# Toeplitz table stored by lags, gates stored as rows, small sums in PSUM, gate columns moved into the Toeplitz stage, and ScalarE issuing zh's transfers

### Which function is being tuned?

```python
mod = silu(c) @ wmod                       # sa, ca, ga, sb, cb, gb per batch
ga, gb = sign(g) * max(|g|, 0.25)          # the gates
h = layernorm(x) * (1 + ca) + sa           # x: 4 x 2048 x 256
def attn(x):                               # S4D block
    h  = layernorm(x, norm1_w, norm1_b)
    K  = mix @ exp(-(softplus(log_tau) * softplus(log_dt))[:, None] * t)
    x  = x + causal_conv(h, K) + D * h     # along the 2048 tokens
    g  = layernorm(x, norm2_w, norm2_b)
    return x + gelu(g @ fc1_w.T + fc1_b) @ fc2_w.T + fc2_b
x = x + ga * attn(h)
h = layernorm(x) * (1 + cb) + sb
out = x + gb * tanh(h @ W0 @ W1 @ W2 + bias)
```

### What was edited?

Five edits. The table `toep_d` is stored in eight pieces of 8 lags from all 128 partitions, where it was eight pieces of 16 channels from 16 partitions; bytes and packet size are the same. The gates are transposed by TensorE into rows and leave in one transfer with rows of 128 words, where six transfers wrote single words. The sum of the softplus series stands in PSUM, and two of VectorE's small tasks change places with the normalisation of the steps -1 and 0. The gate columns are copied out of PSUM in step 1 and worked out behind the fourth pair of the Toeplitz stage. zh's transfers are issued by ScalarE at the end of its step, where SyncE issued them.

```diff
+        mod_c = tile(ctx, "mod_c", [P, 4, KB, B])
+        gate_r = w_raw[0:len(GATES) * KB * B, WEIGHT_BANKS % RAW_RING, 0:P]
+        series = ps[:, SIDE_BANK, 3 * P:3 * P + 2]
...
             def store_gates():
-                sp.wait_ge(gates_set, 1)
-                with nc.allow_non_contiguous_dma(reason="a few hundred words, once"):
-                    for q in GATES:
-                        for k in range(KB):
-                            dst = bass.AP(tensor=gate_d.tensor, offset=q * C + k * P, ap=[[1, P], [len(GATES) * C, B]])
-                            sp.dma_start(dst, gate_c[:, q, k, :]).then_inc(gates_out, 16)
-            def exchange(k):
-                sp.wait_ge(zh_done, k + 1)
-                ...
+                sp.wait_ge(gate_rows, 1)
+                dst = bass.AP(tensor=gate_d.tensor, offset=0, ap=[[P, len(GATES) * KB], [len(GATES) * C, B], [1, P]])
+                sp.dma_start(dst, gate_r).then_inc(gates_out, 16)
...
-            def store_toep(slot):
+            def store_toep(piece):
+                lags = slice(piece * LAGS, (piece + 1) * LAGS)
                 for k in range(KB):
-                    chans = slice(slot * SLOT_CHANS, (slot + 1) * SLOT_CHANS)
-                    row = kpad[chans, k, :]
-                    src = bass.AP(tensor=row.tensor, offset=row.offset + HALF - 1, ap=[row.ap[0], [-1, HALF], [1, HALF]])
-                    dst = toep_d[:, k * P + chans.start:k * P + chans.stop, :].rearrange("s c t -> c s t")
+                    row = kpad[:, k, :]
+                    src = bass.AP(tensor=row.tensor, offset=row.offset + HALF - 1 - lags.start, ap=[row.ap[0], [-1, LAGS], [1, HALF]])
+                    dst = toep_d[lags, k * P:(k + 1) * P, :].rearrange("s c t -> c s t")
                     sp.dma_start(dst, src).then_inc(k_out, 16)
             sp.wait_ge(k_ready, 1)
-            sp.wait_ge(columns_mm, 1)
             for k in range(G):
-                if k == 3:
-                    store_gates()
-                if k == 5:
-                    sp.wait_ge(wf_split, 1)
-                exchange(k)
+                sp.wait_ge(zh_done, k + 1)
                 if k + 6 < G:
                     load_x(k + 6, k % 2)
...
+                if pair == GATE_PAIR + 1:
+                    store_gates()
... ScalarE
+            def exchange(k):
+                if k == 0:
+                    act.wait_ge(k_ready, 1)
+                    act.wait_ge(columns_mm, 1)
+                if k == 5:
+                    act.wait_ge(wf_split, 1)
+                act.wait_ge(zh_done, k + 1)
+                for rows, q in ((top, 0), (bot, 1)):
+                    for half, tokens in enumerate((top, bot)):
+                        act.dma_start(zh[rows, half, k * B * CH:(k + 1) * B * CH], zr[tokens, k % 2, q, :, :].rearrange("p b c -> p (b c)")) \
+                            .then_inc(zh_in[k % 2], 16)
             def step(t, par):
...
                 if 0 <= t < SIDE_JOBS:
                     side_copy(t)
+                if live(t):
+                    exchange(t)
... VectorE
-            absx, y, den, s, s2, q, pos = (spl[:, i, :] for i in range(7))
+            absx, y, den, s, s2, total, pos = (spl[:, i, :] for i in range(7))
+            q = series
...
             for j in range(LOG1P_TERMS - 1, 0, -1):
                 chain(v.scalar_tensor_tensor(q, q, 1.0 / (2 * j + 1), s2, ALU.add, ALU.mult))
+            rest_of(-1, 1)
             chain(v.scalar_tensor_tensor(q, q, 1.0, s, ALU.add, ALU.mult))
...
-            rest_of(-1, 1)
...
+            rest_of(0, 0)
             v.wait_ge(wz_tr, 1)
             v.tensor_copy(w_z[:, :], side[:, P:2 * P]).then_inc(wz_done, 1)
...
-            rest_of(0, 0)
             step(1, 1)
-            gate_columns()
+            v.wait_ge(columns_mm, 1)
+            v.tensor_copy(mod_c[:, :, :, :], mod_columns).then_inc(columns_out, 1)
             sweep(v, step, **dict(FIRST_STEPS, last=G - 2))
... VectorE, Toeplitz stage
+                if pair == 3:
+                    gate_columns()
                 q = weight_bank_at(pair)
                 if q is not None:
                     v.wait_ge(wt_hi, q + 1)
                     low_part(lows[q], tr[:, q % 2, :], highs[q], wt_lo)
... TensorE, Toeplitz stage
+                if pair == GATE_PAIR:
+                    pe.wait_ge(gates_set, 1)
+                    pe.wait_ge(wt_lo, WEIGHT_BANKS - 1)
+                    pe.transpose(tr[0:len(GATES) * KB * B, WEIGHT_BANKS % 2, 0:P], gate_c[:, :, :, :].rearrange("p q k b -> p (q k b)"),
+                                 ident[:, :]).then_inc(gate_tr, 1)
```

More of the change, by code:

```diff
@@ L60, in adaln_block @@
     SLOT_PAIRS = SLOT_CHANS // BANK_CHANS
+    FC1_BANKS = KB * HID // BANK
+    WEIGHT_BANKS = FC1_BANKS + MB * C // BANK
     HALF_STEP = G * B * CH + 8
     BETWEEN = 7104
+    LAG_PIECES = 8
+    LAGS = HALF // LAG_PIECES
     assert N == HALF and B * C == 2 * BANK and KB == 2 and G % 4 == 0 and 2 * HALF == P
@@ L206, in adaln_block @@
         columns_mm, gate_step, gates_set = sem("columns_mm"), sem("gate_step"), sem("gates_set")
+        columns_out = sem("columns_out")
+        gate_tr, gate_rows = sem("gate_tr"), sem("gate_rows")
         decay_done, mix_tr, mix_step, wz_tr, wz_done, dg_done = (sem("decay_done"), sem("mix_tr"), sem("mix_step"),
@@ L348, in adaln_block @@
         N_SP = LOG1P_TERMS + 9
-        FC1_BANKS = KB * HID // BANK
-        WEIGHT_BANKS = FC1_BANKS + MB * C // BANK
-        assert WEIGHT_BANKS + 2 <= PAIRS
+        GATE_PAIR = WEIGHT_BANKS + 1
+        assert GATE_PAIR + 1 < SLOT_PAIRS * (TOEP_SLOTS - 2)
         def weight_bank_at(pair):
@@ L446, in load_weights @@
                 sp.dma_start(dst, src).then_inc(fc_in[ring], 16)
-            def store_toep(slot):
+            def store_toep(piece):
+                lags = slice(piece * LAGS, (piece + 1) * LAGS)
                 for k in range(KB):
-                    chans = slice(slot * SLOT_CHANS, (slot + 1) * SLOT_CHANS)
-                    row = kpad[chans, k, :]
-                    src = bass.AP(tensor=row.tensor, offset=row.offset + HALF - 1, ap=[row.ap[0], [-1, HALF], [1, HALF]])
-                    dst = toep_d[:, k * P + chans.start:k * P + chans.stop, :].rearrange("s c t -> c s t")
+                    row = kpad[:, k, :]
+                    src = bass.AP(tensor=row.tensor, offset=row.offset + HALF - 1 - lags.start, ap=[row.ap[0], [-1, LAGS], [1, HALF]])
+                    dst = toep_d[lags, k * P:(k + 1) * P, :].rearrange("s c t -> c s t")
                     sp.dma_start(dst, src).then_inc(k_out, 16)
             sp.wait_ge(k_ready, 1)
-            sp.wait_ge(columns_mm, 1)
             for k in range(G):
-                if k == 3:
-                    store_gates()
-                if k == 5:
-                    sp.wait_ge(wf_split, 1)
-                exchange(k)
+                sp.wait_ge(zh_done, k + 1)
                 if k + 6 < G:
                     load_x(k + 6, k % 2)
-                if k < TOEP_SLOTS:
+                if k < LAG_PIECES:
                     store_toep(k)
                 if k == TOEP_FROM:
-                    sp.wait_ge(k_out, 16 * KB * TOEP_SLOTS)
+                    sp.wait_ge(k_out, 16 * KB * LAG_PIECES)
                     sp.wait_ge(side_done, SIDE_JOBS)
@@ L487, in _ @@
                     load_toep(pair // SLOT_PAIRS + SLOTS)
+                if pair == GATE_PAIR + 1:
+                    store_gates()
                 if pair in GATE_AT:
                     sp.wait_ge(conv_mm, 2 * pair + 2)
-                    sp.wait_ge(gates_out, 16 * KB * len(GATES))
+                    sp.wait_ge(gates_out, 16)
                     rows(*GATE_AT[pair], gates_in)
@@ L717, in _ @@
             zh_of(G - 1, 1)
+            exchange(G - 1)
             half_states_of(G - 1, 1)
@@ L723, in _ @@
                 act.copy(dst, tr[:, q % 2, :]).then_inc(wt_hi, 1)
+            act.wait_ge(gate_tr, 1)
+            act.copy(gate_r, tr[0:len(GATES) * KB * B, WEIGHT_BANKS % 2, 0:P]).then_inc(gate_rows, 1)
             act.wait_ge(conv_added, CONV_BANKS)
@@ L911, in _ @@
                 chain(v.scalar_tensor_tensor(q, q, 1.0 / (2 * j + 1), s2, ALU.add, ALU.mult))
+            rest_of(-1, 1)
             chain(v.scalar_tensor_tensor(q, q, 1.0, s, ALU.add, ALU.mult))
             chain(v.tensor_scalar(pos, logs[:, :], 0.0, None, ALU.max))
-            chain(v.scalar_tensor_tensor(q, q, 2.0, pos, ALU.mult, ALU.add))
-            chain(v.scalar_tensor_tensor(nega[:, 0:1], q[:, 0:1], -1.0, q[:, 1:2], ALU.mult, ALU.mult))
-            rest_of(-1, 1)
+            chain(v.scalar_tensor_tensor(total, q, 2.0, pos, ALU.mult, ALU.add))
+            chain(v.scalar_tensor_tensor(nega[:, 0:1], total[:, 0:1], -1.0, total[:, 1:2], ALU.mult, ALU.mult))
             v.wait_ge(mix_tr, 1)
@@ L930, in gate_columns @@
             def gate_columns():
-                v.wait_ge(columns_mm, 1)
```

(14 more changed lines are left out.)

### Where does the old version spend its time?

How to read it: one execution, slowest core, us unless ns; L and a number is a source line. 1 busy time by engine, 2 the same in 40 slices (tenths; PEclk the granted TensorE clock), 3 DMA queues, 4 the chain that set the end, 5 groups by cost and what they waited for, 6 DMA issues and landing times.

```text
span 664.4 us, 11803 instructions
## 1 busy us (share of the span) xinstructions
PE 580.5 (87%) x4377; PEld 515.4 (78%) x4377; DVE 517.0 (78%) x763; ACT 339.2 (51%) x629; POOL 304.4 (46%) x189
## 2 busy tenths in 40 slices
PE   5568168477996999999999999999999999999974
PEld 2546155356894989899899998999989999899973
DVE  6789376588765687888878888788897888888864
ACT  3469276685113434636546355463463644636433
POOL 5679465688784232432424325333253242432432
PEclk8589786899997999999999999999999999999996
DMA  6577977878634000202202012021020210202201
GB/s 205 160 165 122 66 179 150 186 179 196 171 84 127 1 1 1 65 1 64 63 0 63 12 51 63 0 63 33 30 63 0 63 55 8 63 0 65 64 1 63
DMA packets 61704, 48.95 MB, mean 74 GB/s; under 512 B 25445, under 2 KB 56298, under 8 KB 61674
## 3 DMA queue, kind: packets, MB, share of 16 engines
q1 hardware_dynamic: 61362, 48.53, 30.1%
q10 hardware_dynamic: 312, 0.01, 0.0%
HBM read 27.54 MB, written 12.60 MB: 60 GB/s over the span
## 4 chain that ended last, share of the span: by engine, by line
PE 72%; issue 8%; POOL 8%; DVE 8%; ACT 3%; DMA 0%; SPq 0%; POOLq 0%; ACTq 0%; DVEq 0%
PE ps L1126 39%; PE ps L1294 28%; PE ps L1270 4%; POOL z L542 4%; POOL h L558 3%; DVE ps L804 1%; DVE spl L911 1%; PE ps L1231 1%; POOL rstd L552 1%; ACT z L643 1%; DVE ym L849 1%; ACT fT L737 0%; DVE hid_lo L999 0%; DVE bn L804 0%; DVE s L1060 0%
## 5 line engine op out<-in xcount | busy, mean ns | idle before, releaser
L732 ACT ACTIVATE gel<-ps,fc1b_c 128x512 f32<-128x512 f32 x128 | 87.6, 685 | 192.0 <-PE ps L1126 145.6
L1294 PE MATMUL ps<-fc_hi,hid_hi 128*128 128x256 f32 x512 | 146.0, 285 | 0.2 <-DVE hid_lo L999 0.2
L1294 PE MATMUL ps<-fc_hi,hid_lo 128*128 128x256 f32 x512 | 144.9, 283 | 0.0
L1294 PE MATMUL ps<-fc_lo,hid_hi 128*128 128x256 f32 x512 | 144.4, 282 | 0.0
L592 POOL TENSOR_TENSOR xr<-s,xr 128x1024 f32<-128x1024 f32 (+1 forms) x17 | 38.7, 2276 | 184.6 <-DVE s L1062 184.6
L999 DVE TENSOR_TENSOR hid_lo<-gel,hid_hi 128x512 fp32r<-128x512 f32 x128 | 114.1, 891 | 4.4
L1126 PE MATMUL ps<-g_hi,fc_hi 128*128 128x512 f32 x256 | 103.0, 402 | 2.3 <-DVE g_lo L999 2.3
L1126 PE MATMUL ps<-g_lo,fc_hi 128*128 128x512 f32 x256 | 101.5, 397 | 0.0
L1126 PE MATMUL ps<-g_hi,fc_lo 128*128 128x512 f32 x256 | 101.4, 396 | 0.0
L1294 PEld LDWEIGHTS ps<-fc_hi,hid_hi 128*128 128x128 f32 x512 | 96.6, 189 | 4.1 <-DVE hid_lo L999 0.6
L1294 PEld LDWEIGHTS ps<-fc_lo,hid_hi 128*128 128x128 f32 x512 | 96.6, 189 | 3.4
(11 more groups left out here) (144 smaller groups left out, 1184.4 us busy)
## 6 DMA issues: line engine op xcount, KB each, us to landing
h<-in_L_attn_x_dram SPq DMA_DIRECT2D x16, 512.0 KB, 5.0
zh<-zr SPq DMA_DIRECT2D x64, 128.0 KB, 3.2
xr<-in_L_attn_x_dram SPq DMA_DIRECT2D x16, 512.0 KB, 4.6
out_dram<-tb SPq DMA_DIRECT2D x15, 512.0 KB, 3.2
toep_d<-kpad SPq DMA_DIRECT2D x16, 256.0 KB, 8.3
toep<-toep_d SPq DMA_DIRECT2D x16, 256.0 KB, 4.0
w_raw<-in_L_attn_fc_w_dram SPq DMA_DIRECT2D x8, 256.0 KB, 4.3
wm<-in_L_wmod_dram SPq DMA_DIRECT2D x1, 1024.0 KB, 11.7
```

The costliest lines, as they stand in the source:

```text
L732: act.activation(gel[:, m % 2, :], f1[:, m % 2, :], ACT.Gelu, bias=fc1b_c[:, m:m + 1]).then_inc(gelu_done, 1)
L1294: last = pe.matmul(by_batch(acc)[:, b, :], g[:, ring, b * P:(b + 1) * P], w[:, m, :], start=m == 0 and n == 0 and b % 2 == 0, stop=m == MB ...
```

### How fast was the old version?

| what | value |
|---|---|
| median of three runs | 668.59 us (667.89 to 669.79) |
| the profiled execution's own time | 666.1 us |
| its span in the profile | 664.4 us |
| busy in the span: PE, DVE, ACT, POOL | 580.5, 517.0, 339.2, 304.4 us |
| 46 to 75 us: DMA engines' busy share, rate | 0.91, 105 GB/s |
| 89 to 161 us: DMA engines' busy share, rate | 0.77, 171 GB/s |
| 164 to 202 us (Toeplitz stage): PE, DVE, POOL busy | 37.01, 26.55, 31.08 of 38 us |

### What happened to the run time?

The kernel now needs 1.8% more time.

The kernel became slower: 680.35 us (679.4 to 682.2) against 668.91 us, ratio 1.0175 with a 95% interval of 1.0147 to 1.0203. The profiled execution took 682.2 us, its span is 680.5 us; that of before took 666.1 us, so the two traces lie 16 us apart where the medians lie 11.4 apart. (The Toeplitz stage has 16 pairs of banks; the text ahead says 32.)

The account below looks back on a forecast made before the run. ScalarE was taken to pace the early scan steps; the rest changed only by the Toeplitz stage and the entry into it. 668.6 - 4 (start) - 3 (steps) + 3 (gate columns) = 664.6; predicted 665 us, range 656 to 671.

Parts of the forecast that it names:

- that ScalarE paces, and that the issue time lies on its path: Scan steps: ScalarE, busy throughout a 6.49 us step, also issues four transfers and paces early steps at 8.9 us.
- stand of 13 us: Scan steps: ScalarE's 13.16 us wait for zh's transfers, while gates left in four-byte words, goes with the single row-wise store.
- a step as the sum of ScalarE's busy time and 2.4 us of issues: Scan steps: 6.49 us plus four issues of about 0.60; eight at 8.9, four at 8.0, three at 7.4 make 125 us.
- 3 us won in the steps: Scan steps: 125 us where 128 were taken before; the removed stall nearly all paid back as issue time.
- the slower case: Scan steps: ScalarE held in the full transfer queue for one 13.16 us stand, about 678 us; slower had chance 0.19.
- 4 us at the start: Before the first step: softplus sums in PSUM and small VectorE work put after the normalisation win 4 us.
- 3 us for gate columns in the Toeplitz stage: Toeplitz stage: 5.6 us of gate columns in VectorE's queue ahead of a weight split, charged as 3 us lost.

### Why was the prediction wrong?

The forecast was 665 us, range 656 to 671, faster. The time was 680.4, slower.

**The main cause.** ScalarE's issuing of zh's four transfers a step made the kernel slower. With the issuing given back to SyncE and all the rest of the change kept, the kernel took 633.5 us: the one edit cost 47 us, and the others together won 35. In the trace the stretch from the first normalisation into zr to that of the last step is 126.4 us before, 136.9 with the change and 94.2 with SyncE issuing; from there to the first Toeplitz matmul it is 6.5, 11.3 and 6.5. That two queues run side by side is not the cause: with two transfers of four on ScalarE and two on SyncE it took 639.4 us.

**Right in part: that ScalarE paces, and that the issue time lies on its path.** The prediction said that ScalarE's removed stand of 13 us would be paid back as issue time on ScalarE. It was, and more. But ScalarE did not pace alone: in the step from 76.51 to 87.17 us the chain held 5.6 us of VectorE and TensorE. Once the issues were put ahead of the side copy (in which ScalarE takes the result of a few matmuls for weights and tables, TensorE's side job, out of PSUM), the chain held ScalarE's work and issues: 9.4 us a step in the early ones beside the 8.9 forecast, and 8.2 in the next four beside 8.0.

**Wrong, the step that failed: a step as the sum of ScalarE's busy time and 2.4 us of issues.** Fifteen steps were put at 125 us and took 136.9. Two things were missed. First the size: four issues took 2.42 to 2.68 us in the late steps, but 2.6 to 4.1 in most of the early ones, while SyncE's loads and table stores were going out; single issues of a group grew, to 1.47 or 2.11 us, where the prediction took 0.60 for each. Second the place: at the end of the step they stand behind the side copy, which waits for TensorE, which waits for `ym` (VectorE's product with the states), which waits for `st` (ScalarE's copy of the states), and the next `st` waits for the issues. So issue time and TensorE's time add up in one loop of 10 us (66.05 to 136.02 us over seven steps), where 8.9 and then 8.0 were forecast. With the issues moved ahead of the side copy the fifteen steps took 128.8 us and the kernel 672.3: of the 12 us that the steps ran over their forecast, the place is 8, and the remaining 4 go with issues longer than 2.4 us. Of the 47 us that the issuing cost beside SyncE's, the place is the smaller part, 8, and the issue time, which the forecast had in it, the larger: with the issues ahead of the side copy the steps were still 34.6 us longer than with SyncE issuing (128.8 against 94.2), 2.3 a step.

The loop also slowed TensorE. Its granted clock in the steps averaged 0.84 with the change and 0.96 with SyncE issuing, so it stood at the lower of its two levels, 1.2 GHz and not 2.4, for more of the time. It had idled 4.28 us ahead of a y product (TensorE's eight matmuls on `ym`) that then took 3.49 us; with 1.68 us of idling ahead, the same eight matmuls took 1.99. Ten of the thirteen y products that waited for `ym` took 3.1 to 3.8 us in the change, and none with SyncE issuing. An idle stretch was not always followed by the slower level: three products took 1.99 us behind 2.7 to 3.2 us of it. With the issues ahead of the side copy the clock was as low, 0.85, but TensorE had left the chain of waits. How much of the 8 us the low clock makes in the loop of the change is not shown.

**Wrong: 3 us won in the steps.** They lost 10.5. The sum set fifteen steps, 125 us, against 128 us that also hold the normalisation ahead of the first zr; from zr to zr it was 126.4, so 1 us was won by its own terms. What could be won was not seen either: before, with the 13 us stand left out, a step averaged some 7.5 us, and only a few showed the undisturbed 6.5. Stores of the table from 16 partitions held zh's transfers back in SyncE's queue. This was not priced at all, since bytes and packets stayed the same. With SyncE issuing, storing by channels from 16 partitions in place of lags from 128 cost 21.5 us (655.1 against 633.5); SyncE then needed up to 8.0 us for zh's four issues, where it had needed 2.4, and ScalarE stood 22.5 us for zh. The Trainium skill, SBUF — State Buffer, section Door 1, says that a transfer's rate goes by how many of the 16 ports its partitions reach, and that 16 partitions reach four. The runs agree in direction: a store of 256 KB landed in a median of 7.1 us from 16 partitions and 4.8 from 128, in a mixed stream of transfers.

**Right: the stand of 13 us came with the gates' single words.** In the kernel before, SyncE stood 8.63 us over the six transfers of words, and its zh issues of the next two steps took 4.04 and 11.63 us:

```profile
58.08 8.63 SPq L417 DMA_DIRECT2D gate_d<-gate_c  x6
...
74.23 11.63 SPq L424 DMA_DIRECT2D zh<-zr  x4
```

With SyncE issuing, the gates as rows and the table by channels still, the longest wait for zh was 4.2 us. Of what stood in the queue, the words alone were gone; no run puts back the words and nothing else.

**Near by chance: the slower case.** The prediction had the kernel at about 678 us if ScalarE were held for 13.16 us in a full transfer queue. The time came out near that, but not for that reason: ScalarE's longest single issue took 2.17 us, and no zr waited for zh.

**Wrong: 4 us at the start.** The forecast gave 4 us for VectorE's softplus sum in PSUM and the new order. The series in PSUM no longer stalled (its eight operations took 1.57 us, before 5.49), but four small operations follow it behind the normalisation, and the two that read and write SBUF alone took 1.97 and 2.25 us where they had taken 0.17. The first normalisation of the steps began at 28.93 us against 29.28. The rows show what the stalls go with, GpSimd's work beside them:

```profile
17.67 2.35 POOL L552 TENSOR_TENSOR h<-z,shift_scale 128x1024 f32<-128x1024 f32 x1
...
17.89 0.16 DVE L928 SCALAR_TENSOR_TENSOR ps<-ps,spl 128x2 f32<-128x2 f32 x1
...
20.16 2.34 POOL L536 TENSOR_TENSOR z<-z,shift_scale 128x1024 f32<-128x1024 f32 x1
```

The stalled operations, begun at 18.08 and 20.27 us, end at 20.05 and 22.52, and these two GpSimd operations end at 20.02 and 22.50; the one at 17.89, which writes PSUM, ran beside the first of them in 0.16. In the kernel before, the 2.28 us of the sum ended at 19.37, with a GpSimd operation that ended at 19.33. So the new order only put other operations beside GpSimd's. That this is the cause is read from these times; no run tests it.

**Too high: 3 us for gate columns in the Toeplitz stage.** A weight transposition waited 0.40 us for the split behind them. The stage lost 1.7 us in all, most of it in its first y product, which took 3.56 us after TensorE's wait of 4.67 us for zh, against 1.99 before.

**Not seen: the last transfers.** The sum has no term for the end of the steps, which lost 4.8 us. The last transfers of zh landed 7.03 us after their issue, 2.34 before, because SyncE's weight loads no longer stood behind them in one queue. With the weight loads held back until zh was there, these transfers landed in under 2 us; the time of that run, 678.6 us, was not clear of the change's.

What stays open: why the last issues of a group stretch while SyncE's loads are out, and how the 14 us that the rest won (655.1 us with SyncE issuing and the table by channels, against 669.1 before) divide between the gates and the smaller edits.

### What carries over to other kernels?

Before an issue of transfers is moved to a computing engine, take its time from the rows at its worst, not at its median, and follow the engine's next instructions: what waits for them, and does the engine wait for that in turn? Two issues a step hid behind activations already under way and cost 6 us in all; four did not and cost 47, with what followed from them in TensorE and at the end of the steps. And measure the edits of a bundle apart, since here one loss hid a gain of 35 us.

### What was not expected of the hardware?

An engine's issue can begin while activations that stand ahead of it are still running: an issue began at 67.08 us while the activation ahead of it ran from 66.90 to 67.38, and the next activation of the queue started at 67.28. Two small VectorE operations with all operands in SBUF took 1.97 and 2.25 us in place of 0.17, each ending within 0.03 us of a GpSimd operation that ran beside it. Storing the same bytes in the same packets of 256 bytes from 128 partitions and not from 16 shortened the steps from 9.5 to 6.5 us. The Trainium skill, DMA: Bandwidth & Descriptors, section Issuing engines are not separate DMA queues, says that issuing from several engines saves only the time to initiate, usually small beside the transfer. Here it was not small: 0.47 to 2.17 us for an issue beside a landing of 4.4 us in the median, on the engine that paces.
